# Second attention: one projection job placed ahead of the four transposes of probabilities

## The chip, the cores and the metric

The kernel runs on one core of a Trainium2 chip. The metric is the device time of one execution in microseconds (us). Engines are named as in the profile: PE is TensorE's matmul stream, PEld its weight loads, ACT is ScalarE, DVE is VectorE, POOL is GpSimd, and SP is SyncE, which here only issues DMAs.

## What is computed

Two transformer layers in float32 over 64 sequences of 128 tokens with 128 channels; each layer is a cross-attention on a context of 77 rows and then a mixture of experts. The change lies in the second attention alone, of 16 heads with 64 channels each:

```python
x = x + _L0_xattn_ref(_layernorm(x), ctx_1024, ...)
x = x + _L0_ffn_ref(_layernorm(x), ...)
x = x + _L1_xattn_ref(_layernorm(x), ctx_1024, ctx_1024, mask_BxSxS2_bk1, Wq, Wk, Wv, Wo, bo)
x = x + _L1_ffn_ref(_layernorm(x), ...)

def _L1_xattn_ref(q, k, v, mask, Wq, Wk, Wv, Wo, bo):
    qh, kh, vh = heads_split(q @ Wq), heads_split(k @ Wk), heads_split(v @ Wv)
    dots = jnp.einsum('bhid,bhjd->bhij', qh, kh) * scale
    dots = jnp.where(mask[:, None, :, :], mask_value, dots)
    attn = jax.nn.softmax(dots, axis=-1)
    out = jnp.einsum('bhij,bhjd->bhid', attn, vh)
    return out.transpose(0, 2, 1, 3).reshape(b, n, h * d) @ Wo + bo
```

## The kernel before

The second attention is `fused_attention`. Wq is multiplied into Wk, and Wv into Wo, before the loop, so that each head has one 128x128 matrix for its keys (A) and one for its values (VW). The work is cut into 128 units n: eight heads (half of the 16) of one sequence. Four sequences make a group, so eight units make a group, and four units make a half of it (the same eight heads for four sequences). The loop runs over 128 slots; slot n works on three units at once, on each engine in an order written out by hand:

- PE (from L1247): `scores(n+1)`, the mask and three passes for each of two banks (L1204 and the helper lines L58 to L60); `transposes(n-1)`, four 128x128 transposes of the probabilities into the PSUM bank PT (L1214); the slot's first two projection jobs; `last_transpose(n-1)` (L1219), which takes the remaining 104 columns into the same bank PT and so must wait until ACT has copied the first four out; the other jobs; `values(n-1)` (L1235), five pairs of accumulating matmuls.
- ACT (from L1017): `turned(n-1)`, the copy of PT to SBUF (L1005, 128x512), on which `last_transpose(n-1)` waits; the first job's eviction; `exponential(n+1)` (L999); `turned_rest(n-1)` (L1010, 128 columns), on which the fifth pair of `values` waits; the other jobs' evictions.
- DVE (from L1127): maximum and subtraction of unit n+1 (L1082, L1086), the first job's low part (L1075), statistics, sums and reciprocals (L1092, L1095), the other jobs' low parts.
- POOL: `weigh(n+1)`, the product with the reciprocals (L945). The transposes of a unit come a whole slot later.
- SP: `flatten`, which writes a half's projected values to DRAM (L906) and, when these writes have landed, reads them back in another layout (L915, L917); once in eight slots `inputs` loads the next group's mask and context (L893, L897). All stand in one queue in program order.

A projection job computes, for the next half, the keys of one head ("k", three passes of 308 columns, evicted by ACT at L986 and DVE at L1075) or a third of the values of four heads ("v", three passes of 512 columns, evicted by ACT alone at L993). Jobs take the four PSUM banks R in turn; a job waits until the bank's last user has been evicted.

The lists `fronts[n]` say which jobs a slot has. With n % 4 of 3, 0 and 1 there are four: k, v, k, v (below a **four-job slot**). With n % 4 = 2 there are two: k, k (a **two-job slot**), and once in eight slots (n % 8 = 2) two more behind them: "xt" and "ct", the transposes of the next group's tokens and of its context (L1170, L1175; "ct" waits for the context's load). The last five slots have none. Slots 0 to 122 have jobs: 31 of them are two-job slots and 92 four-job slots; slot 0 has no transposes.

`scores(n+1)` of the first unit of a half stands in a slot with n % 4 = 3, right behind a two-job slot, and waits there until all eight keys of the half are evicted (`wait_released`); the last two of them are the two jobs of the slot before.

Of the kernel before, what the change touches and what calls it, by code (L numbers as in the profile page):

```python
# [55 lines left out]
def passes(nc, out, left, right, start=True, stop=True):  # L56

    nc.tensor.matmul(out, left[0], right[0], start=start, stop=False)  # L58
    nc.tensor.matmul(out, left[0], right[1], start=False, stop=False)  # L59
    return nc.tensor.matmul(out, left[1], right[0], start=False, stop=stop)  # L60
# [682 lines left out]
def fused_attention(nc, const, X, MV, ctx_in, mask_in, wq_t, wk_t, wv_t, wo, bo, VS):  # L743
# [16 lines left out]
    def unit(n):  # L760

        g, s, j = n // 8, n // 4 % 2, n % 4
        return g, s, j, GB * g + j

    fronts = {}
# [29 lines left out]
    with ExitStack() as ctx:  # L795
# [73 lines left out]
        def wait_released(eng, *keys):  # L869

            last = {}
            for key in keys:
                k = place[key]
                last[k % R3] = max(last.get(k % R3, 0), k // R3 + 1)
            for bank, count in last.items():
                eng.wait_ge(ring_done[bank], count)
# [4 lines left out]
        with nc.Block() as block:  # L881
# [79 lines left out]
            @block.scalar  # L961
            def _(act):
                def weights(i):
                    act.wait_ge(made, i + 1)
                    dst = (A if i < 4 else VW)[0][:, i % 4 * 4:i % 4 * 4 + 4, :]
                    nc.scalar.copy(dst.rearrange("p h d -> p (h d)"), R[:, i % R3, :]).then_inc(w_hi, 1)

                def front(key):
                    k = place[key]
                    bank = k % R3  # L970
                    act.wait_ge(ring_full, k + 1)
                    if key[0] == "xt":
                        g = key[1]
                        if g >= 2:
                            act.wait_ge(s_full, 8 * (g - 1))
                        nc.scalar.copy(xT[0][:, g % 2, :], R[:, bank, :]).then_inc(hi_done, 1)
                    elif key[0] == "ct":
                        g = key[1]
                        if g >= 2:
                            act.wait_ge(ring_full, place["v", 2 * (g - 2) + 1, 2, 1] + 1)  # L980
                        nc.scalar.copy(cT[0][:, g % 2, :], R[:, bank, 0:GB * KL]).then_inc(hi_done, 1)
                    elif key[0] == "k":
                        half, h = key[1:]
                        if half >= 2:
                            act.wait_ge(s_full, 4 * (half - 1))
                        nc.scalar.copy(K[0][:, half % 2, :, h * KL:(h + 1) * KL],  # L986
                                       R[:, bank, 0:GB * KL].rearrange("p (b k) -> p b k", k=KL)).then_inc(hi_done, 1)
                    else:
                        half, t, q = key[1:]
                        if half:  # L990
                            act.wait_ge(vs_out[t], 16 * len(PIECES[t]) * half)
                        rows = TROWS[t]
                        nc.scalar.copy(VR[0:rows, t, 512 * q:512 * (q + 1)], R[0:rows, bank, :]  # L993
                                       ).then_inc(ring_done[bank], 1)

                def exponential(n):
                    act.wait_ge(sub_done, n + 1)
                    p = Pm[:, n % PB, :]
                    nc.scalar.activation(p, p, ACT.Exp).then_inc(exp_done, 1)  # L999

                def turned(n):
                    if n >= 2:
                        act.wait_ge(val_done, n - 1)
                    act.wait_ge(pt_full, 2 * n + 1)
                    nc.scalar.copy(PTs[:, n % 2, 0:CH - 1, :].rearrange("p c q -> p (c q)"), PT[:]  # L1005
                                   ).then_inc(pt_done, 1)

                def turned_rest(n):
                    act.wait_ge(pt_full, 2 * n + 2)
                    nc.scalar.copy(PTs[0:LASTROWS, n % 2, CH - 1, :], PT[0:LASTROWS, 0:P]).then_inc(pt_done, 1)  # L1010

                for i in range(8):
                    weights(i)
                for key in fronts[-1]:
                    front(key)
                exponential(0)
                for n in range(NU):  # L1017
                    todo = list(fronts.get(n, ()))
                    if n:
                        turned(n - 1)  # L1020
                    if todo:
                        front(todo.pop(0))
                    if n + 1 < NU:
                        exponential(n + 1)
                    if n:
                        turned_rest(n - 1)
                    for key in todo:
                        front(key)
                turned(NU - 1)
                turned_rest(NU - 1)  # L1030
# [118 lines left out]
            def _(pe):  # L1149
# [11 lines left out]
                def front(key):  # L1161
                    k = place[key]
                    bank = k % R3
                    if k >= R3:
                        pe.wait_ge(ring_done[bank], k // R3)
                    if key[0] == "xt":
                        g = key[1]
                        pe.wait_ge(xn_done, GB * (g + 1))
                        for j in range(GB):
                            last = pe.transpose(R[:, bank, j * P:(j + 1) * P], xn[:, j, :], const.ident[:])  # L1170
                    elif key[0] == "ct":
                        g = key[1]
                        pe.wait_ge(ctx_loaded, 16 * (g + 1))
                        for j in range(GB):
                            last = pe.transpose(R[:, bank, j * KL:(j + 1) * KL], cx[:, j, :], const.ident[0:KL, 0:KL])  # L1175
                    elif key[0] == "k":
                        half, h = key[1:]
                        g, head = half // 2, half % 2 * HH + h
                        if h == 0 and half % 2 == 0:
                            wait_released(pe, ("ct", g))  # L1180
                        last = passes(nc, R[:, bank, 0:GB * KL], [a[:, head, :] for a in A],
                                      [x[:, g % 2, :] for x in cT])
                    else:
                        half, t, q = key[1:]
                        g, rows = half // 2, TROWS[t]
                        head = half % 2 * HH + 4 * q
                        last = passes(nc, R[0:rows, bank, :], [x[:, g % 2, t * P:t * P + rows] for x in cT],
                                      [w[:, head:head + 4, :].rearrange("p h d -> p (h d)") for w in VW])
                    last.then_inc(ring_full, 1)

                def scores(n):
                    g, s, j, b = unit(n)
                    if j == 0:
                        if s == 0:
                            wait_released(pe, ("xt", g))
                            pe.wait_ge(mask_done, g + 1)
                        wait_released(pe, *half_keys(2 * g + s))
                    if n:
                        pe.wait_ge(sub_done, n)
                    x = [x[:, g % 2, j * P:(j + 1) * P] for x in xT]  # L1200
                    for q in range(2):
                        k = [k[:, (2 * g + s) % 2, j, 4 * KL * q:4 * KL * (q + 1)] for k in K]
                        out = S[:, q, 0:4 * KL]
                        pe.matmul(out, const.ident_bf[:], mb[:, g % 2, j, :].unsqueeze(1).to_broadcast([P, 4, KL]),  # L1204
                                  start=True, stop=False)
                        last = passes(nc, out, x, k, start=False)
                    last.then_inc(s_full, 1)
# [39 lines left out]
                for n in range(NU):  # L1247
                    if n + 1 < NU:
                        scores(n + 1)
                    if n:  # L1250
                        transposes(n - 1)
                    todo = fronts.get(n, ())
                    for key in todo[:2]:
                        front(key)
                    if n:
                        last_transpose(n - 1)
                    for key in todo[2:]:
                        front(key)
                    if n:
                        values(n - 1)  # L1260
# [1133 lines left out]
```

## Time and profile before

| what | us |
|---|---|
| median of 3 runs | 2564.97 (2557.15 to 2565.49) |
| the profiled execution | 2576.84 |
| its span, first to last instruction | 2574.7 |
| second attention's loop, from the first scores to the last values | 1196 to 1892 of the span |
| PE busy over the whole span | 2061.1 (80%) |
| DVE busy over the whole span | 1686.8 (66%) |
| ACT busy over the whole span | 1165.7 (45%) |

Times in the trace are counted from the span's start. The profile draws 40 slices of the span; the second attention is slices 19 to 29, where PE is at 9 tenths in nearly all, DVE at 7 to 8 and ACT at 4 to 5. A time row of an instruction gives its start and its duration; what stands in square brackets is the engine's idle time before it and what ended it. Matmuls are pipelined and their ends are modelled, so the distance between two starts says more than a duration.

### The profile page before, as it was taken

The page shows a single profiled execution, that of the slowest core. Times are in us where ns is not written, and L with a number is a line of the kernel's source. Part 1 is how long each engine was busy: PE and PEld are TensorE (multiplying, and loading weights), DVE is VectorE, ACT ScalarE, POOL GpSimd, SP SyncE. Part 2 cuts the span into 40 slices and gives each one's busy share as a digit, 9 for nine tenths or more (in the row PEclk, how much of TensorE's full clock was granted, in tenths as well). Part 3 has the DMA queues.
Part 4 walks back from the last instruction along what each step waited for, and adds up shares of the span by engine and source line. Part 5 has one row for each costly group of instructions (what it writes and reads, how often), then busy time and mean ns, then how long its engine had stood idle before and what let it go on. Part 6 is the DMA issues. An engine that isn't in the chain of part 4 may idle for free. (4 is left out here: it accounts for less than half of the span.)

```text
span 2574.7 us, 38357 instructions
## 1 busy us (share of the span) xinstructions
PE 2061.1 (80%) x12390; PEld 1748.2 (68%) x12390; DVE 1686.8 (66%) x3663; ACT 1165.7 (45%) x2196; POOL 722.3 (28%) x820
## 2 busy tenths in 40 slices
PE   5988988989568899976999999999970008999992
PEld 5988888888356677765888888888850006777771
DVE  6666666665567877764787878787763005777775
ACT  3545545544334444433555555555540005555551
POOL 3212212210413400001222222222244762444441
PEclk9998999988789999997999999999995559999996
DMA  1000000000099400003444444444401116666666
GB/s 30 14 14 7 13 13 7 13 2 1 0 153 188 148 0 0 0 20 79 124 121 122 119 125 127 120 125 124 127 19 38 53 49 214 198 218 205 202 217 196
DMA packets 292328, 228.07 MB, mean 89 GB/s; under 512 B 29973, under 2 KB 269081, under 8 KB 287008
## 3 DMA queue, kind: packets, MB, share of 16 engines
q1 hardware_dynamic: 283104, 209.44, 29.7%
q0 software_dynamic: 9088, 16.94, 1.9%
q8 instruction: 70, 1.15, 0.2%
q14 instruction: 66, 0.54, 0.1%
HBM read 141.87 MB, written 86.27 MB: 89 GB/s over the span
## 5 line engine op out<-in xcount | busy, mean ns | idle before, releaser
L945 POOL TENSOR_TENSOR L_Pm<-L_Pm,L_inv 128x616 f32<-128x616 f32 x128 | 155.8, 1217 | 517.7 <-DVE L_inv L1095 517.7
L2274 ACT ACTIVATE E_G<-E_U,E_B 128x512 f32<-128x512 f32 x256 | 176.6, 691 | 230.8 <-PE E_U L60 229.9
L701 PE MATMUL L_R<-L_V,L_PTs 77*128 77x72 f32 x2048 | 250.0, 276 | 0.0
L701 PEld LDWEIGHTS L_R<-L_V,L_PTs 77*128 77x128 f32 x2048 | 247.7, 195 | 2.8
L1958 POOL DMA_INDIRECT slots_out<-E_YS,E_XI x156 | 167.0, 1070 | 250.0 <-DVE E_YS L1991 207.0
L58 PE MATMUL E_Y<-E_GP,E_W 128*128 128x512 f32 x412 | 176.5, 428 | 47.8 <-DVE E_GP L2250 37.1
L397 POOL CAST L_kbd<-L_kst 32x308 fp32r<-32x308 f32 x256 | 112.4, 439 | 344.9 <-DVE L_kst L529 333.2
L2250 DVE TENSOR_TENSOR E_GP<-E_G,E_GP 128x512 fp32r<-128x512 f32 x256 | 189.3, 739 | 8.8
L1005 ACT COPY L_PTs<-L_PT 128x512 f32<-128x512 f32 x128 | 75.2, 588 | 262.6 <-PE L_PT L1214 262.6
L1976 DVE SCALAR_TENSOR_TENSOR E_G<-E_U,E_BI,E_SL 128x512 f32<-128x512 f32 x156 | 117.2, 751 | 114.9 <-ACT E_SL L2026 93.0
L455 ACT COPY L_PTs<-L_PT 77x512 f32<-77x512 f32 x256 | 138.3, 583 | 98.0 <-PE L_PT L681 95.7
L1235 PEld LDWEIGHTS L_Y<-L_VF,L_PTs 128*128 128x128 f32 (+1 forms) x1280 | 164.1, 194 | 23.4 <-ACT L_PTs L1010 8.4
L1235 PE MATMUL L_Y<-L_VF,L_PTs 128*128 128x128 f32 (+1 forms) x1280 | 172.9, 280 | 4.6 <-ACT L_PTs L1010 4.6
L449 ACT ACTIVATE L_Sm<-L_Sm 128x616 f32<-128x616 f32 x128 | 91.8, 717 | 187.1 <-DVE L_Sm L550 186.8
L1082 DVE TENSOR_REDUCE L_top<-L_S 128x8 f32<-128x616 f32 x128 | 102.3, 799 | 112.5 <-PE L_S L60 112.5
L2026 ACT ACTIVATE E_SL<-E_U,E_BI 128x512 f32<-128x512 f32 x156 | 107.5, 689 | 142.2 <-PE E_U L60 77.5
L2059 PE MATMUL E_T<-ident,E_XI 128*128 128x128 f32 x156 | 24.2, 279 | 181.1 <-DMA E_BI<-L_ffn_bias 181.0
L59 PE MATMUL E_Y<-E_GP,E_W 128*128 128x512 f32 x412 | 164.7, 400 | 0.0
L60 PE MATMUL E_Y<-E_GP,E_W 128*128 128x512 f32 x412 | 164.3, 399 | 0.0
L2248 DVE CAST E_GP<-E_G 128x512 fp32r<-128x512 f32 x256 | 121.6, 475 | 57.4 <-ACT E_G L2274 56.7
L58 PEld LDWEIGHTS E_Y<-E_GP,E_W 128*128 128x128 f32 x412 | 78.3, 190 | 112.1 <-DVE E_GP L2250 51.4
L681 PE MATMUL L_PT<-ident,L_Sm 128*77 128x128 f32 x1024 | 150.8, 295 | 2.8 <-ACT L_Sm L449 2.0
(266 smaller groups left out, 5784.9 us busy)
## 6 DMA issues: line engine op xcount, KB each, us to landing
E_W<-weight_parts SPq DMA_DIRECT2D x39, 1024.0 KB, 5.9
L_VF<-values_flat SPq DMA_DIRECT2D x128, 256.0 KB
E_W<-weight_parts SPq DMA_DIRECT2D x39, 512.0 KB, 6.7
values_flat<-L_VR SPq DMA_DIRECT2D x64, 308.0 KB
slots_in<-E_blank SPq DMA_DIRECT2D x1, 10140.0 KB, 86.9
E_XI<-slots_in SPq DMA_DIRECT2D x39, 260.0 KB, 2.8
E_YI<-slots_out SPq DMA_DIRECT2D x16, 512.0 KB, 6.3
L_VF<-values_flat SPq DMA_DIRECT2D x128, 52.0 KB
```

The costliest lines, as they stand in the source:

```text
L58: nc.tensor.matmul(out, left[0], right[0], start=start, stop=False)
L59: nc.tensor.matmul(out, left[0], right[1], start=False, stop=False)
L60: return nc.tensor.matmul(out, left[1], right[0], start=False, stop=stop)
L455: nc.scalar.copy(PTs[:, st % 2, cc, :], PT[0:KL, cc, :]).then_inc(pt_done, 1)
L681: last = pe.transpose(PT[0:KL, cc, k * P:(k + 1) * P], Sm[:, st % 2, 4 * cc + k, :], const.ident[:])
L701: last = pe.matmul(R[:, bank, k * VW:(k + wide) * VW], PTs[:, st % 2, slot // 4, slot % 4 * P:(slot % 4 + 1) * P], V[:, par, j, head:head ...
L945: nc.gpsimd.tensor_tensor(p, p, inv[:, n % PB].unsqueeze(2).to_broadcast([P, HH, KL]), ALU.mult).then_inc(p_done, 1)
L1235: last = pe.matmul(Y[:, j * P:(j + 1) * P], PTs[0:rows, n % 2, c, :], VF[0:rows, n % FB, c, :], start=False, stop=s == 1 and c == CH - 1, ...
L1958: nc.gpsimd.indirect_dma_start(prep.YD, bass.IndirectOffsetOnAxis(ap=XI[:, i % XB, j, P:P + 1].bitcast(U32), axis=0), YS[i % 2][:, j, :], ...
L2248: nc.vector.tensor_copy(GP[0][:, c % 4, :], G[:, c % 4, :]).then_inc(h_done, 1)
L2250: nc.vector.tensor_tensor(GP[1][:, c % 4, :], G[:, c % 4, :], GP[0][:, c % 4, :].bitcast(F32), ALU.subtract).then_inc(l_done, 1)
L2274: nc.scalar.activation(G[:, c % 4, :], U[:, c % 4, :], ACT.Gelu, bias=B1[:, c:c + 1]).then_inc(g_done, 1)
```

## The change

On PE, a slot's first job (always a "k") moves from behind the four transposes to ahead of them; the second job stays between the transposes and the last transpose. On ACT, the eviction of the first job moves from behind the copy of the transposes to ahead of it. Nothing else moves: the numbering of the jobs and of their banks, DVE's order, POOL's and SP's are as before.

```diff
 (ACT)
                 for n in range(NU):
                     todo = list(fronts.get(n, ()))
+                    if todo:
+                        front(todo.pop(0))
                     if n:
                         turned(n - 1)
-                    if todo:
-                        front(todo.pop(0))
                     if n + 1 < NU:
                         exponential(n + 1)
 (PE)
                     if n + 1 < NU:
                         scores(n + 1)
+                    todo = fronts.get(n, ())
+                    for key in todo[:1]:
+                        front(key)
                     if n:
                         transposes(n - 1)
-                    todo = fronts.get(n, ())
-                    for key in todo[:2]:
+                    for key in todo[1:2]:
                         front(key)
                     if n:
                         last_transpose(n - 1)
```

## Rows read from the trace of the kernel before

**Rows 1.** Windows: us, busy PE, PEld, DVE, ACT, POOL, PEclk, DMA: slots 59, 60, 123-126.

```profile
1528.79:1535.49 6.70, 6.70 (x36) 6.16 (x35) 3.49 (x6) 3.10 (x7) 0.65 (x1) 0.73 0.44 127
1535.49:1540.51 5.02, 5.02 (x37) 4.61 (x35) 3.22 (x6) 2.92 (x7) 0.72 (x2) 1.00 0.51 148
1869.25:1886.25 17.00, 13.15 (x93) 11.04 (x94) 10.44 (x18) 5.83 (x12) 4.35 (x4) 1.00 0.22 65
```

**Rows 2.** Waits of PE, 1205 to 1890: who for whom, us in total, times, longest.

```profile
PE L_R L1175 <- DMA L_cx<-ctx: 24.1, 9, 9.3
PE L_S L1204 <- DVE L_K L1075: 19.9, 22, 1.0
PE L_PT L1219 <- ACT L_PTs L1005: 3.7, 5, 0.7
```

**Rows 3.** Timeline (start, us, engine, line, operation): PE in four-job slot 60.

```profile
1536.62 0.60 PE L1214 MATMUL L_PT<-ident,L_Pm 128*128 128x128 f32 x4
...
1536.98 0.39 PE L58 MATMUL L_R<-L_cT,L_A 128*128 128x308 f32 x1
...
1537.49 0.39 PE L58 MATMUL L_R<-L_VW,L_cT 128*128 128x512 f32 x1
...
1538.18 0.27 PE L1219 MATMUL L_PT<-ident,L_Pm 128*104 128x128 f32 x1
...
1538.43 0.30 PE L59 MATMUL L_R<-L_cT,L_A 128*128 128x308 f32 x1
```

**Rows 4.** Timeline of ACT in the same slot.

```profile
1537.31 0.59 ACT L1005 COPY L_PTs<-L_PT 128x512 f32<-128x512 f32 x1 [2.15 <-PE L_PT L1214]
...
1538.49 0.72 ACT L999 ACTIVATE L_Pm<-L_Pm 128x616 f32<-128x616 f32 x1 [0.27 <-DVE L_Pm L1086]
```

**Rows 5.** Timeline of PE in slot 123, which has no jobs.

```profile
1870.39 0.60 PE L1214 MATMUL L_PT<-ident,L_Pm 128*128 128x128 f32 x4
1871.72 0.32 PE L1219 MATMUL L_PT<-ident,L_Pm 128*104 128x128 f32 x1 [0.73 <-ACT L_PTs L1005]
1871.87 1.08 PE L1235 MATMUL L_Y<-L_VF,L_PTs 128*128 128x128 f32 x8
```

**Rows 6.** Timeline of slot 0: jobs straight behind scores, no transposes.

```profile
1200.17 0.30 PE L58 MATMUL L_R<-L_cT,L_A 128*128 128x308 f32 x1
...
1200.59 0.39 PE L58 MATMUL L_R<-L_VW,L_cT 128*128 128x512 f32 x1
...
1200.79 0.42 ACT L986 CAST L_K<-L_R 128x308 fp32r<-128x308 f32 x1 [1.08 <-PE L_R L60]
```

**Rows 7.** Timeline: from two-job slot 66 to slot 67.

```profile
1572.27 0.29 PE L1204 MATMUL L_S<-L_mb,ident_bf 128*128 128x308 bf16 x1 [0.74 <-DVE L_K L1075]
...
1572.52 0.47 DVE L1070 TENSOR_TENSOR L_cT<-L_R,L_cT 128x308 fp32r<-128x308 f32 x1
```

**Rows 8.** Timeline of PE: starts of slots 3, 66, 74 and 123.

```profile
1224.94 0.47 PE L1204 MATMUL L_S<-L_mb,ident_bf 128*128 128x308 bf16 x1
...
1566.87 0.30 PE L1204 MATMUL L_S<-L_mb,ident_bf 128*128 128x308 bf16 x1
...
1608.69 0.30 PE L1204 MATMUL L_S<-L_mb,ident_bf 128*128 128x308 bf16 x1
...
1869.25 0.30 PE L1204 MATMUL L_S<-L_mb,ident_bf 128*128 128x308 bf16 x1 [0.97 <-DVE L_K L1075]
```

**Rows 9.** Timeline: starts of slots 36 and 56, a half's first write on SP.

```profile
1403.44 0.30 PE L1204 MATMUL L_S<-L_mb,ident_bf 128*128 128x308 bf16 x1
...
1404.80 0.75 SPq L906 DMA_DIRECT2D values_flat<-L_VR  x2
...
1509.41 0.30 PE L1204 MATMUL L_S<-L_mb,ident_bf 128*128 128x308 bf16 x1
...
1514.13 0.75 SPq L906 DMA_DIRECT2D values_flat<-L_VR  x2
```

## The prediction

> **What bounds the kernel now.** I read the waits of the second attention first, then PE's timeline slot by slot, then ACT's beside it, and last the slots that differ from the rule. PE's waits there name few things [rows 2]: 24.1 us for the context's load, nine times; 19.9 us for the last low part of a key, 22 times; 3.7 us for ACT's copy, at `last_transpose`, five times. Nothing waits for POOL's probabilities: the four transposes come a slot after them and stand in no row of this view. A four-job slot has no gap at all: its transposes, jobs and last transpose follow one another [rows 3], so there PE is the bound, and any hole that is put into its stream lengthens the slot. A two-job slot is another matter: behind it the next half's scores wait for the chain through ACT's exponential and DVE's sums to the last key's low part, 0.74 us in slot 66 and 0.97 us before slot 123 [rows 7, 8]. There PE has that much to spare.
>
> The place to look at is the last transpose. It writes the bank that ACT must first copy out. In a slot without jobs it is seen waiting: transposes at 1870.39, last transpose at 1871.72, so 1.33 us is the shortest way from the one to the other, through ACT's copy [rows 5]. In a four-job slot the way is 1.56 us (1536.62 to 1538.18) because two jobs stand between [rows 3]; the copy is covered with 0.23 us to spare.
>
> **The change, part by part.** It adds and removes no instruction. *The key job ahead of the transposes on PE.* Between transposes and last transpose one job is left, the "v". Its three passes take 0.69 us (1537.49 to 1538.18), the transposes 0.36 (1536.62 to 1536.98) [rows 3]. One thing moves with it: a key job takes 0.51 us behind the transposes [rows 3] but 0.42 straight behind scores (1200.17 to 1200.59) [rows 6], so 0.09 us of the transposes' tail falls on whatever follows them, and will now fall on the "v". The way becomes 0.36 + 0.09 + 0.69 = 1.14 us where ACT's copy needs 1.33. So the last transpose waits at least 1.33 - 1.14 = 0.19 us. Queued behind it on PE are two jobs, the values and the next scores, and for those wait ACT, DVE and POOL: the whole slot moves.
>
> After a wait the stream also starts up worse. Behind a last transpose that had waited the next matmul starts 0.15 us later [rows 5]; in a four-job slot the second pass of the next job starts 0.25 us behind the last transpose (1538.18 to 1538.43) [rows 3]. A pass in a key job takes 0.42 / 3 = 0.14, so behind a wait that second pass comes at 0.15 + 0.14 = 0.29, or at 0.15 + 0.23 = 0.38 if the first pass is drawn out by 0.09 as behind the transposes. That adds 0.04 to 0.13. A four-job slot thus loses between 0.19 and 0.32 us; I take the middle, 0.25, near 0.19 + 0.04.
>
> *The eviction first in ACT's slot.* ACT idles 2.15 us before the copy now [rows 4]. The key's eviction can start 0.20 us behind its last pass (1200.59 to 1200.79) [rows 6], which is 0.20 behind the start of the transposes; it takes 0.42 and is over at 0.62. The copy starts 0.69 behind the transposes' start (1536.62 to 1537.31) [rows 3, 4]. So the eviction hides in ACT's idle time and costs nothing; were its start as late as the copy's own, it would hold the copy up, which is a rival below. The exponential behind them waits for DVE's subtraction [rows 4]: the slot's first 0.42 us of eviction have left its place, so it isn't delayed either. DVE takes the key's low part behind the subtraction as before.
>
> *Waits that the job is moved past.* The first key of a new group needs the context's low part: DVE starts it at 1572.52 and takes 0.47 us, 0.72 us into slot 67 [rows 7]; the job comes at the end of the scores, 1.13 us into the slot (1535.49 to 1536.62 in slot 60) [rows 1, 3]. The cover is 0.4 us; were it gone, each of 15 such slots would lose what is missing. No DMA changes its place in SP's queue.
>
> *Two-job slots.* The last transpose comes 0.42 us later there (the job ahead of it), since even before it was held by ACT's copy. The spare 0.74 us and more [rows 7] takes that in: cost nothing.
>
> *Sum.* Of 92 four-job slots, slot 0 has no transposes: 91 x 0.25 = 23 us, with ends 91 x 0.19 = 17 and 91 x 0.32 = 29.
>
> *What is given back.* Slots 66 to 73 are eight undisturbed ones: 41.82 us. Fifteen such periods are 627.3 us; slots 3 to 122 took 644.3 [rows 8]. The 17 us are the waits for the context [rows 2] and slots at the low clock behind some of them: slot 59 took 6.70 us with a granted clock of 0.73, that is part at 1.2 GHz and part at 2.4 [rows 1]. Some 15 of these can go (slot 3, at the low clock, follows the start-up's wait of 9.3). The context's load stands on SP behind a half's first write, and two four-job slots lie between that and the job that needs it: with 0.5 us more time there, eight waits shrink by 4 us together. More may go: SP falls behind PE. A half's first write starts 1.36 us after the slot's end in one place and 4.72 us five halves later [rows 9], 0.67 per half; three longer slots add 0.75 us to each half, which stops that. I take the middle of 4 and 15, some 9 us.
>
> Net: +23 - 9 = **+14 us**. Against the profiled execution that is 2576.8 + 14 = 2591; it lies 11.9 us above the median of the runs, and I apply the difference to the median: 2565 + 14 = **2579 us**.
>
> **The Trainium skill on clocks.** The row first: in slots 123 to 126 PE stood still 3.85 of 17.00 us, in holes of 0.73 us and less, and the granted clock stayed at 1.00 [rows 1, 5]. The Trainium skill ("TensorE: Matmul & The Clock Gate", section "A second HAM failure mode: psum-queue depth-cycling") says that many small idle times between groups of matmuls can make the clock swing between its two levels. By that rule this change would cost more than its holes, as the last rival has it; the trace disagrees for holes three times as long as those that I expect.
>
> **Rivals.**
> 1. *The stall goes into SP's slack.* Lower end of the stall (17) and everything given back (15): +2 us, 2567, no change that can be measured. For it speaks SP's falling behind [rows 9]; against it that the load's waits are few and the larger ones partly come from single slow transfers.
> 2. *Faster: the last transpose isn't held.* If ACT's copy now ends earlier relative to the "v" job, the hole is nothing and only the gain is left: with all 15 us of context waits and cold slots gone, 2550; even then the longer slots that free them are missing, so less is likely. It decides at a stall of 0.16 us per slot (15 / 91). Against it stands the 1.33 us [rows 5], which holds whatever stands in between.
> 3. *ACT's slot is too tight.* If the key's eviction starts 0.33 us behind its last pass instead of 0.20 (0.69 less the transposes' own 0.36 [rows 3, 4]), it ends at 0.75 and holds the copy 0.06 us; with the upper stall, 91 x 0.38 = 35, less 4: +31, 2596.
> 4. *The clock drops.* If one four-job slot per period ran as slot 59 did, each would cost 6.70 - 5.02 = 1.68 us more than slot 60 took [rows 1], 15 of them 25 us on top of the forecast: 2604.
>
> **How the numbers follow.** The forecast (stall between its ends, part given back; 2570 to 2592) has 0.71, rival 1 0.16, rival 2 0.04, rival 3 0.05, rival 4 0.04. A measurement of this kernel tells about 0.3% (7.7 us) from no change. Slower by more than that: nearly all of the forecast, rivals 3 and 4, 0.78; within it: rival 1 and the edge of the forecast, 0.17; faster: 0.05. The range 2566 to 2592 takes in rival 1 and the forecast's own ends.
>
> **What would show it.** In the trace after: a wait of `last_transpose` for ACT's L1005 in some 90 four-job slots, last transpose 1.33 us behind the transposes, four-job slots near 5.27 us instead of 5.02, two-job slots unchanged, fewer and shorter waits for the context, and ACT's eviction of the first key ahead of the copy with a small gap before the copy. I am wrong if four-job slots still run without a hole, if the copy starts more than 0.69 us behind the transposes, or if the low clock spreads.

## The result and the profile after

The changed kernel takes 2578.14 us (median of 14 runs, 2567.76 to 2581.52); the kernel before, run beside it, 2560.12 (14 runs, 2553.15 to 2565.49). The ratio is 1.0067, 95% interval 1.0054 to 1.0080: 18 us slower. The two profiled executions tell much less: 2579.79 us after against 2576.84 before, 3 us apart.

PE's slot 60 after, from the timeline, with ACT's rows and one of PEld's beside it (start, us, engine, line, operation, and in brackets the idle time before it); it answers to [rows 3, 4]:

```profile
1531.81 0.30 PE L1204 MATMUL L_S<-L_mb,ident_bf 128*128 128x308 bf16 x1
...
1532.94 0.30 PE L58 MATMUL L_R<-L_cT,L_A 128*128 128x308 f32 x1
...
1533.37 0.60 PE L1214 MATMUL L_PT<-ident,L_Pm 128*128 128x128 f32 x4
1533.57 0.42 ACT L986 CAST L_K<-L_R 128x308 fp32r<-128x308 f32 x1 [1.86 <-PE L_R L60]
1533.72 0.48 PE L58 MATMUL L_R<-L_VW,L_cT 128*128 128x512 f32 x1
...
1534.04 0.40 PE L59 MATMUL L_R<-L_VW,L_cT 128*128 128x512 f32 x1
1534.06 0.59 ACT L1005 COPY L_PTs<-L_PT 128x512 f32<-128x512 f32 x1
1534.27 0.40 PE L60 MATMUL L_R<-L_VW,L_cT 128*128 128x512 f32 x1
...
1534.69 0.13 PEld L1219 LDWEIGHTS L_PT<-ident,L_Pm 128*104 128x104 f32 x1 [0.47 <-ACT L_PTs L1005]
1534.70 0.32 PE L1219 MATMUL L_PT<-ident,L_Pm 128*104 128x128 f32 x1
1534.77 0.39 PE L58 MATMUL L_R<-L_cT,L_A 128*128 128x308 f32 x1
...
1535.00 0.30 PE L59 MATMUL L_R<-L_cT,L_A 128*128 128x308 f32 x1
...
1537.10 0.30 PE L1204 MATMUL L_S<-L_mb,ident_bf 128*128 128x308 bf16 x1
```

From the transposes (1533.37) to the last transpose (1534.70) it is 1.33 us, the figure of the slot without jobs [rows 5]. The last pass of the value job starts at 1534.27 and the pass before it 0.23 earlier, so by that distance the job is done streaming at 1534.50 and PE then stands still for 0.20 us. No bracket on a PE row says so: the row of that pass is drawn 0.40 us long, to 1534.67, and covers all but 0.03 of the hole. The row of the weight load for the last transpose does say it: PEld stood idle for 0.47 us, until ACT's copy. All 91 four-job slots that have transposes show 1.28 to 1.34 us from the first transpose to the last; before, they showed 1.54 or more. The slot takes 5.29 us (1531.81 to 1537.10), where it took 5.02 [rows 1].

PEld's wait for ACT's copy and PE's waits from 1205 to 1890 after, the latter to be held against [rows 2] (us in total, times, longest):

```profile
PEld L_PT L1219 <- ACT L_PTs L1005: 65.7, 126, 1.0
...
PE L_S L1204 <- DVE L_K L1075: 19.9, 30, 1.0
PE L_PT L1219 <- ACT L_PTs L1005: 12.4, 35, 0.7
PE L_R L1175 <- DMA L_cx<-ctx: 7.3, 1, 7.3
PE L_Y L1235 <- ACT L_PTs L1010: 0.9, 4, 0.2
```

PEld's same wait before:

```profile
PEld L_PT L1219 <- ACT L_PTs L1005: 4.8, 5, 1.0
```

The eight waits for the context in the middle of the loop are gone; one is left, at the start. PE's 35 waits for ACT's copy are those of two-job slots and of slots without jobs; not one of the 91 four-job slots is among them, for the reason just seen. They stand in PEld's row: 126 waits are these 35 and the 91. Its 65.7 us are not the price of the holes: in slot 60 PEld idled for 0.47 us and PE for 0.20.

The starts of slots 3 and 123 after, as in [rows 8], and the window of the loop (us, busy PE, PEld, DVE, ACT, POOL, PEclk, DMA):

```profile
1222.53 0.47 PE L1204 MATMUL L_S<-L_mb,ident_bf 128*128 128x308 bf16 x1
...
1872.86 0.30 PE L1204 MATMUL L_S<-L_mb,ident_bf 128*128 128x308 bf16 x1 [0.97 <-DVE L_K L1075]
```

```profile
1205.00:1890.00 685.00, 641.41 (x4315) 543.03 (x4314) 515.79 (x1146) 373.37 (x834) 181.82 (x155) 0.99 0.44 121
```

Slots 3 to 122 take 650.3 us against 644.3 before: +6.0, so in these two executions 16 of the 22 us that the holes cost came back.

### The profile page after: what moved, and what is told of

It reads as the page before. It is cut to its first block and busy times, and to the rows that moved or that the text cites. A ratio compares the mean times of both kernels' runs of the same rounds, so it can differ in the third digit from the quotient of the medians.

```text
span 2577.7 us, 38356 instructions
## 1 busy us (share of the span) xinstructions
PE 2070.9 (80%) x12389; PEld 1733.4 (67%) x12390; DVE 1689.4 (66%) x3663; ACT 1176.6 (46%) x2196; POOL 722.8 (28%) x820
## 5 line engine op out<-in xcount | busy, mean ns | idle before, releaser
L986 ACT CAST L_K<-L_R 128x308 fp32r<-128x308 f32 x256 | 107.9, 422 | 261.4 <-PE L_R L60 261.4
L1235 PEld LDWEIGHTS L_Y<-L_VF,L_PTs 128*128 128x128 f32 (+1 forms) x1280 | 162.2, 192 | 16.7 <-issue 7.7
```

Of the source, the lines that this page charges most:

```text
L1235: last = pe.matmul(Y[:, j * P:(j + 1) * P], PTs[0:rows, n % 2, c, :], VF[0:rows, n % FB, c, :], start=False, stop=s == 1 and c == CH - 1, ...
```

## The experiments

All stand against the kernel before (2556 to 2560 us in the same sets of runs). "Loop" is the time of slots 3 to 122 in the profile of the kernel; slots are in us.

| kernel | median us | ratio, 95% interval | loop | four-job slot | two-job slot |
|---|---|---|---|---|---|
| before | 2556 to 2560 | 1 | 644.3 | 5.03 | 5.38 |
| changed | 2578.1 | 1.0067, 1.0054 to 1.0080 | 650.3 | 5.28 | 5.38 |
| E1 PE's order alone | 2582.0 | 1.0098, 1.0065 to 1.0131 | 654.3 | 5.28 | 5.44, 5.60 |
| E2 ACT's order alone | 2599.5 | 1.0172, 1.0142 to 1.0202 | 674.8 | 5.54 | 5.38 |
| E3 one job ahead, two between | 2559.1 | 0.9988, 0.9963 to 1.0014 | 630.7 | 5.03 | 5.38 |
| E6 two jobs ahead, none between | 2646.0 | 1.0344, 1.0292 to 1.0396 | 717.6 | 5.96 | 5.55 |
| E4 before, context early | 2547.2 | 0.9965, 0.9946 to 0.9984 | 632.5 | 5.03 | 5.38 |
| E5 changed, context early | 2568.3 | 1.0040, 1.0025 to 1.0056 | 649.2 | 5.28 | 5.38 |
| E8 as E4, SP's writes ahead | 2539.3 | 0.9939, 0.9916 to 0.9961 | 627.3 | 5.03 | 5.38 |
| E11 as E8, changed order | 2571.5 | 1.0037, 1.0013 to 1.0062 | 649.5 | 5.28 | 5.38 |
| E7 as E4, keys early | 2548.4 | 0.9963, 0.9937 to 0.9989 | 632.2 | 5.03 | 4.25 to 5.9 |
| E9 as E8, keys early | 2518.8 | 0.9853, 0.9829 to 0.9878 | 597.1 | 5.03 | 4.25, 4.49 |
| E10 before, profiled again | 2565.1 | 1.0013, 0.9988 to 1.0039 | 637.3 | 5.03 | 5.38 |

The four-job figure is that of the usual slot; those with n % 8 = 1 are 0.86 us longer (the bias in `values`), in E7 by 0.86 to 2.5. Where two figures stand for two-job slots, 5.44 and 4.49 are those that also hold the "xt" and "ct" jobs.

**E1, PE's order alone.** ACT copies first, as before.

```diff
 (ACT, against the changed kernel)
-                    if todo:
-                        front(todo.pop(0))
                     if n:
                         turned(n - 1)
+                    if todo:
+                        front(todo.pop(0))
```

> PE's order as in the changed kernel (first key job ahead of the transposes), ACT's order as before (copy of the transposes first, then the first key's eviction). Theory, that the hole in front of the last transpose is 1.33 us less the 1.14 us that are left between, and that the eviction hides in ACT's idle time: the same as the changed kernel, last transpose 1.33 us behind the transposes, four-job slots 5.28 us, about +18 us over the kernel before. Rival, that the eviction ahead of the copy makes part of the hole: four-job slots shorter than 5.28 (5.22 if it held the copy 0.06 us) and a smaller loss, some +12 us.

Four-job slots are 5.28 us, so ACT's eviction takes no part in the hole, and the rival (a smaller loss) falls. But "the same as the changed kernel" isn't right for the profiled loop either: two-job slots grew to 5.44 and 5.60 us, 4 us in the loop. Slot 62 shows how, in rows of ACT, DVE and PE:

```profile
1541.55 0.59 ACT L1005 COPY L_PTs<-L_PT 128x512 f32<-128x512 f32 x1 [2.35 <-PE L_PT L1214]
1542.03 0.42 ACT L986 CAST L_K<-L_R 128x308 fp32r<-128x308 f32 x1
1542.34 0.73 ACT L999 ACTIVATE L_Pm<-L_Pm 128x616 f32<-128x616 f32 x1
...
1542.48 0.48 DVE L1075 TENSOR_TENSOR L_K<-L_R,L_K 128x308 fp32r<-128x308 f32 x1 [0.22 <-ACT L_K L986]
...
1544.89 0.29 PE L1204 MATMUL L_S<-L_mb,ident_bf 128*128 128x308 bf16 x1 [1.12 <-DVE L_K L1075]
```

The key's eviction is late, DVE waits 0.22 us for it in the chain that ends in the next half's scores, and the exponential has lost the gap of 0.17 us that stood before it in the changed kernel. Once the job is ahead on PE, the eviction belongs ahead on ACT. The times alone don't show it: the intervals of E1 and of the changed kernel overlap.

**E2, ACT's order alone.** PE as before.

```diff
 (PE, against the changed kernel)
-                    for key in todo[:1]:
-                        front(key)
                     if n:
                         transposes(n - 1)
-                    for key in todo[1:2]:
+                    for key in todo[:2]:
                         front(key)
```

> ACT's order as in the changed kernel, PE's as before (transposes, key, value job, last transpose). Theory: the copy of the transposes now has to stand behind the eviction of a key that PE makes only after the transposes. The key's last pass ends 0.36 + 0.51 = 0.87 us behind the transposes' start, its eviction starts 0.20 later, the copy 0.31 behind that, at 1.38 instead of 0.69; the last transpose is held until 1.38 + 0.64 = 2.02 instead of coming at 1.56. Four-job slots 5.02 + 0.46 + 0.05 = 5.53 us, 91 of them +46 us, less 5 to 15 that the context's waits give back: +31 to +41 us. Rival, that ACT's order is of no account because ACT is idle for half of the time: within 5 us of the kernel before.

Slot 60:

```profile
1532.84 0.60 PE L1214 MATMUL L_PT<-ident,L_Pm 128*128 128x128 f32 x4
...
1533.91 0.42 ACT L986 CAST L_K<-L_R 128x308 fp32r<-128x308 f32 x1 [2.52 <-PE L_R L60]
1534.22 0.59 ACT L1005 COPY L_PTs<-L_PT 128x512 f32<-128x512 f32 x1
...
1534.87 0.32 PE L1219 MATMUL L_PT<-ident,L_Pm 128*104 128x128 f32 x1 [0.30 <-ACT L_PTs L1005]
```

The copy starts 1.38 us behind the transposes, the last transpose comes at 2.03, within a hundredth of what was expected; the loss of some 42 us lies just above the 31 to 41 expected. On an engine that is idle for half of the time, an order still costs if an instruction is put behind one that cannot run yet.

**E3, the cover restored.** The first job stays ahead, and the third moves in between.

```diff
 (PE, against the changed kernel)
-                    for key in todo[1:2]:
+                    for key in todo[1:3]:
                         front(key)
                     if n:
                         last_transpose(n - 1)
-                    for key in todo[2:]:
+                    for key in todo[3:]:
```

> The changed kernel, but with two jobs (value and key) instead of one between the four transposes and the last one; the first key stays ahead of them and ACT's order is the changed one. Theory: between the transposes and the last transpose lie 0.36 + 0.09 + 0.69 + 0.42 = 1.56 us, more than the 1.33 that ACT's copy needs, so no last transpose is held in a four-job slot, these take 5.02 us again and the time is that of the kernel before, within 0.3%. Rival, that the job ahead of the transposes itself costs (a later start of the copy, ACT's eviction in front of it): four-job slots stay longer than 5.1 us and at least half of the 18 us remains.

No last transpose is held in four-job slots: 1.57 us after the transposes, as expected. Slot 27:

```profile
1352.48 0.60 PE L1214 MATMUL L_PT<-ident,L_Pm 128*128 128x128 f32 x4
...
1354.05 0.27 PE L1219 MATMUL L_PT<-ident,L_Pm 128*104 128x128 f32 x1
```

The 18 us are gone (ratio 0.9988), though ACT's order is still the changed one: the loss is the missing job between transposes and last transpose, not the job in front and not the eviction. E3's profiled loop, at 630.7, is shorter than the kernel before's because this execution waited for the context only twice in its middle; it is the slots that compare.

**E6, the hole at full size.** Both front jobs ahead (`todo[:2]` in front of `transposes`, nothing behind).

> The changed kernel with both jobs of the slot's front (key and value) ahead of the transposes and none between them and the last one. Theory: the last transpose always waits the full 1.33 us, so a four-job slot is 1.13 scores + 0.42 + 0.69 jobs + 1.33 + the rest of 2.39 us = 5.96 us, 91 x 0.93 = 85 us; two-job slots have the exponential held some 0.14 us by the later copy, 31 x 0.14 = 4. Together about +85 to +90 us over the kernel before. Rival, that the clock falls with holes of a microsecond in every slot: slots of more than 6.5 us and over +130 us.

PE and ACT in slot 59:

```profile
1555.58 0.60 PE L1214 MATMUL L_PT<-ident,L_Pm 128*128 128x128 f32 x4
1556.27 0.59 ACT L1005 COPY L_PTs<-L_PT 128x512 f32<-128x512 f32 x1 [0.76 <-PE L_PT L1214]
...
1556.90 0.32 PE L1219 MATMUL L_PT<-ident,L_Pm 128*104 128x128 f32 x1 [0.73 <-ACT L_PTs L1005]
```

Again 1.32 us from transposes to last transpose; four-job slots take 5.96 us as expected, and the kernel +86 us. From 1300 to 1800 its granted clock (behind the busy times of PE, PEld, DVE, ACT and POOL) is 1.00 in spite of a hole in every four-job slot:

```profile
1300.00:1800.00 500.00, 431.08 (x2920) 369.29 (x2920) 350.24 (x783) 248.35 (x567) 123.17 (x105) 1.00 0.40 111
```

**E4 and E5, no wait for the context.** The context of a group is loaded half a group earlier on SP; E4 has the order of before, E5 the changed one.

```diff
 (SP; the load of cx, with its wait, becomes context(g))
                 inputs(0)
+                context(0)
+                context(1)
 ...
                     if n % 8 == 0 and n // 8 + 1 < NG:
                         inputs(n // 8 + 1)
+                    if n % 8 == 4 and n // 8 + 2 < NG:
+                        context(n // 8 + 2)
```

> The kernel before, with the context of a group loaded half a group earlier on SP (the second group's at the start), so that no job waits for it. Theory, that the timed executions hold fewer of these waits than the profiled one of the kernel before: in the profile no wait for the context is left and the loop is some 27 us shorter than in that profile (15 in the middle, 12 at the start), while the time falls by less, some 12 to 18 us, because most of what is left to gain is at the start. Rival, that the timed executions wait as the profiled one did: the time falls by 27 us too.

> The changed kernel with the same early load of the context. With no wait for the context in either kernel nothing can be given back, so the difference to the kernel before with the early load is the holes alone: 91 x 0.25 = 23 us (five sixths of the four-job slots being 5.28 instead of 5.02, the rest longer by as much), in the times and in the profiles alike. Rival, that part of a hole is taken up elsewhere in the loop: 18 us or less, as without the early load.

E4 gains 10 us in the times, less than either theory expected. In the profile nothing waits for the context, yet its loop is 632.5 us (1216.85 to 1849.35), 5 above fifteen periods of 41.82; ACT there waits for the buffer that SP's writes empty (a row of ACT's waits from 1205 on), and slot 111 ran partly at the low clock. E5's loop is 649.2, fifteen undisturbed periods of its own.

```profile
ACT L_VR L999 <- DMA values_flat<-L_VR: 17.5, 18, 1.8
```

The starts of slots 3 and 123, E4's and E5's:

```profile
1216.85 0.29 PE L1210 MATMUL L_S<-L_mb,ident_bf 128*128 128x308 bf16 x1 [1.02 <-DVE L_K L1081]
...
1849.35 0.30 PE L1210 MATMUL L_S<-L_mb,ident_bf 128*128 128x308 bf16 x1 [0.97 <-DVE L_K L1081]
```

```profile
1206.70 0.29 PE L1210 MATMUL L_S<-L_mb,ident_bf 128*128 128x308 bf16 x1 [0.48 <-DVE L_K L1081]
...
1855.88 0.30 PE L1210 MATMUL L_S<-L_mb,ident_bf 128*128 128x308 bf16 x1 [0.97 <-DVE L_K L1081]
```

In the times E5 is 21.1 us above E4, near the 23 of the holes alone; in the profiled loops it is 16.7, not the 23 expected there too, for E4's loop still had 5 us to give. E8 and E11 test that.

**E8 and E11, SP out of the way.** E4 and E5 with the write of the next third of values issued ahead of the reads of the one before.

```diff
 (SP; flatten's first half becomes written(), its wait and its reads become read())
+                owed = []
+                def flatten(half, t):
+                    written(half, t)
+                    if owed:
+                        read(*owed.pop())
+                    owed.append((half, t))
```

> The kernel before with the early load of the context, and on SP the write of the next third of values issued ahead of the reads of the third before, so that SP no longer sits through each write's landing before it issues the next. Theory: PE's own slots (41.8 us for eight) set the time here, so only what was left of waits for transfers goes, some 5 us in the profile (632.5 to 627 for slots 3 to 122) and less in the times: 2540 to 2547. Rival, that SP was not behind: no change.

> The changed order of PE and ACT on top of the kernel with the early context and SP's writes ahead of its reads, in which no transfer is waited for. Theory, that nothing can be given back there: the difference to that kernel (2539.3 us) is the holes alone, 91 x 0.25 = 23 us: 2562, and slots 3 to 122 take 649 instead of 627.3 in the profile. Rival, that some 5 us of the holes are taken up in any case: 2557.

Again the starts of slots 3 and 123, E8's and E11's:

```profile
1205.51 0.29 PE L1221 MATMUL L_S<-L_mb,ident_bf 128*128 128x308 bf16 x1 [0.97 <-DVE L_K L1092]
...
1832.80 0.30 PE L1221 MATMUL L_S<-L_mb,ident_bf 128*128 128x308 bf16 x1 [0.97 <-DVE L_K L1092]
```

```profile
1214.02 0.29 PE L1221 MATMUL L_S<-L_mb,ident_bf 128*128 128x308 bf16 x1 [0.43 <-DVE L_K L1092]
...
1863.51 0.30 PE L1221 MATMUL L_S<-L_mb,ident_bf 128*128 128x308 bf16 x1 [0.97 <-DVE L_K L1092]
```

Here no engine but SP waits for a transfer, and the loops are 627.3 us, the forecast's fifteen undisturbed periods, and 649.5: the changed order costs 22.2 us, 0.247 for each of the 90 four-job slots among them. The times say 32 us between the two, more than the 23 expected, but they are from different sets of runs; as a difference of their ratios to the kernel before it is 1.0037 - 0.9939 = 0.0098, 25 us, with intervals of 6 us on either side. So the profiled loops show that no part is given back where nothing can be, and the times don't speak against it.

**E10, the kernel before profiled again.** No edit.

> The kernel before, unchanged, for a second profile of it. Its first profile came from an execution of 2576.8 us, where its timed executions run 2546 to 2572. Theory, that the waits for the context vary from one execution to the next and the first profile caught many: slots 3 to 122 take 628 to 640 us instead of 644.3, with fewer than eight waits for the context in the middle of the loop, and the execution takes 2550 to 2568 us. Rival, that recording the profile brings the waits about: again some 644 us and eight or more waits.

The loop took 637.3 us (1219.42 to 1856.67), and PE's waits for the context came to 19.1 us in nine (us in total, times, longest):

```profile
PE L_R L1175 <- DMA L_cx<-ctx: 19.1, 9, 8.5
```

So the waits are there again, eight in the middle, though the loop lost 10 us to them where it had lost 17. "Fewer than eight" was wrong, the rest held. How much of them an execution without a profile has, no run here shows directly. E8 bounds it: without these waits it is 17 us faster in the times (its ratio allows 10 to 21). In profiles E8 saves 17 us in the loop and 10 at the start (slots 0 to 2) against the first profile of the kernel before, 10 and 9 against the second. By estimate, then, the timed executions held 7 or 8 us of it in the loop, if the start cost them as much as in the profiles.

**E7 and E9, a version that beats both.** In two-job slots the second key is evicted ahead of the exponential on ACT, and its low part made ahead of the sums on DVE; E7 on top of E4, E9 on top of E8.

```diff
 (ACT)
+                    if n % 4 == 2 and todo:
+                        front(todo.pop(0))
                     if n + 1 < NU:
                         exponential(n + 1)
 (DVE)
-                    for key in todo[:1]:
+                    first = 2 if n % 4 == 2 else 1
+                    for key in todo[:first]:
                         front(key)
 ...
-                    for key in todo[1:]:
+                    for key in todo[first:]:
                         front(key)
```

> The kernel before with the early load of the context, and in two-job slots the second key evicted ahead of the exponential on ACT and ahead of the statistics and sums on DVE; PE's order as before. Theory, that two-job slots are set by the chain from the exponential through the sums to the last key's low part, and not by PE: the next half's scores find the keys ready, two-job slots fall from 5.38 us to 4.3 to 4.6, 31 x 0.8 to 1.1 = 25 to 33 us under the kernel before with the early load, some 2517. Rival, that DVE, with sums and reciprocals now later, holds the next slot's softmax and the gain is given back: within 10 us of that kernel.

> As the kernel with the keys evicted early in two-job slots, and SP's writes ahead of the reads. Theory, that with early keys the two-job slots are short and the loop was then held by SP's chain of writes and reads (two-job slots between 4.25 and 5.9 us from one to the next): with that chain loosened they are all 4.3 to 4.6 us and the time falls by 20 to 30 us against the kernel with the writes ahead alone, to some 2515 to 2525. Rival, that DVE's later sums hold them: little change, 2540 to 2548.

E7 missed: some two-job slots fell to 4.25 us, others rose as far as 5.9, and the time is E4's. The waits of SP and of ACT from 1205 on, E7's first and E9's second, are these:

```profile
SPq L917 <- DMA values_flat<-L_VR: 422.6, 94, 6.9
...
ACT L_VR L999 <- DMA values_flat<-L_VR: 87.2, 60, 3.1
```

```profile
SPq L907 <- ACT L_VR L1010: 200.6, 57, 7.3
SPq L919 <- DMA values_flat<-L_VR: 41.5, 32, 1.8
```

In E7 SP sat 422.6 us waiting for its writes to land, no more than in E4 (427.5), but now against shorter slots: ACT waited 87.2 us, 60 times, for the buffer that these writes empty, where it had waited 17.5 in E4. The copies queued behind it on ACT came late, and PE with them. In E9 SP waits 41.5 us for landings, ACT none, and SP waits for ACT to hand it values instead. Then all two-job slots are 4.25 or 4.49 us and the kernel takes 2518.8 us, 1.5% under the kernel before and 20 under E8. The transfers had been a second bound just behind PE, and that, not DVE's later sums, is where E7's gain went: E9 has the same order on DVE.

## Why the prediction was right, point by point

**The hole.** 1.33 us from transposes to last transpose was taken from slots without jobs and held in the changed kernel and in E6. The way that is left was put at 1.14: the transposes took 0.35 (1533.37 to 1533.72), the value job's first pass 0.32 instead of 0.23, the 0.09 of the transposes' tail, and with the other two passes the job ends at 1534.50, 1.13 behind. The restart was put at 0.29 to 0.38; the second pass comes 0.30 behind the last transpose (1534.70 to 1535.00). That this met the lower end is partly luck: the next pass starts 0.07 behind the last transpose, not 0.15, and the second 0.23 behind that, not the 0.14 of the lower end; the two errors cancel. Together 0.25 us per four-job slot, forecast 0.25, measured 0.247. E3 shows that this is the cause: with the cover back, the loss is gone.

**ACT.** The eviction starts 0.20 us behind the transposes' start, ends at 0.62, and the copy starts at 0.69 (1533.57, 1533.99, 1534.06), as forecast; rival 3 didn't happen. That moving the eviction costs nothing was right; what I hadn't seen is that leaving it behind would cost 4 us in the loop, as E1's profile shows.

**Two-job slots.** 5.38 us before and after; the 0.42 us by which their last transpose comes later went into the wait for the last key, as forecast. Ahead of slot 67 that wait was 0.74 [rows 7] and is now, in PE's timeline:

```profile
1569.85 0.29 PE L1204 MATMUL L_S<-L_mb,ident_bf 128*128 128x308 bf16 x1 [0.31 <-DVE L_K L1075]
```

**What is given back: the term that was mis-sized.** I put 9 us between 4 and 15. In the profiled pair it was 16 (the loop rose by 6.0 where holes cost 22), in the times 23 - 18 = 5. The mechanism was right: with longer slots SP no longer falls behind, and its first write of a half starts 0.51 us after the slot's end (1531.81 to this row) where it had slipped to 4.72 [rows 9]:

```profile
1532.32 0.75 SPq L906 DMA_DIRECT2D values_flat<-L_VR  x2
```

How the waits went shows in slot 58, which starts at 1520.32 before and at 1521.16 after. Rows of the kernel before come first:

```profile
1522.32 0.45 SPq L897 DMA_DIRECT2D L_cx<-ctx  x1
...
1526.03 0.75 PE L1175 MATMUL L_R<-ident,L_cx 77*128 77x77 f32 x4 [2.49 <-DMA L_cx<-ctx]
```

```profile
1517.79 0.45 SPq L897 DMA_DIRECT2D L_cx<-ctx  x1
...
1524.64 0.43 PE L1175 MATMUL L_R<-ident,L_cx 77*128 77x77 f32 x4
```

Before, SP issued the load 2.00 us after the slot's start, after, 3.37 us ahead of it. In all nine waits of the first profile PE went on 3.1 to 4.0 us behind the issue. So the large waits are late issues and not the slow transfers that I held against rival 1, and the term wasn't eight waits shortened by 0.5 us each: with SP caught up, every one in the middle was gone.

What was wrong is the size for the timed executions. The profile before came from an execution of 2576.8 us, 17 above the median of the later runs, and its loop had 17 us of such waits and of slots at the low clock behind them; a second profile, of an execution of 2564 us, had 10. I had noted that the profile lay above the median and applied the whole difference nonetheless. The waits vary from one execution to the next, and I should have taken less than the profile shows. The forecast's +14 against a median of 2565 met 2578 closely also because the median of the kernel before came out 5 us lower; as a difference, +14 stands against +18 (14 to 20 by the interval).

**The sign that I said to look for.** I expected a wait of `last_transpose` in some 90 four-job slots of the waits view. PE's row of that wait lists none of them. The sign is there all the same, in PEld's row: 5 waits before, 126 after. On PE itself the hole shows as a distance between starts.

**Clock.** The last rival didn't happen: 0.99 over the changed loop, and 1.00 in E6 with holes of 0.73 us in every four-job slot. In the changed kernel's profile the low clock is in slots 2 and 3 alone, at the wait of 7.3 us at the start. The rule of the Trainium skill ("TensorE: Matmul & The Clock Gate", section "A second HAM failure mode: psum-queue depth-cycling") doesn't bite with the holes of these two kernels. In the other profiles of this loop the low clock stood in or behind some of the slots with waits for the context of 1.7 us and more, but for one slot: E4's slot 111, where PE had waited 0.83 and 0.96 us in the slot before and nothing waited for the context. Its window (read as the window above):

```profile
1784.62:1791.21 6.59, 6.59 (x36) 6.06 (x37) 3.69 (x8) 3.17 (x7) 1.29 (x2) 0.74 0.39 114
```

Why the clock fell there and not in E6, no run here shows.

## What to carry to other kernels

Where one engine fills a buffer twice in a row and another must empty it in between, count the work that stands between the two fills: it has to last as long as the round trip (here 1.33 us), and a job taken out of that place costs what is missing, in every turn. Move the second engine's step together with the first one's, even where it looks idle. And before a wait seen in one profile is booked as something to win back, see whether the timed executions have it: a profile that lies above the median may hold more of it than they do.

## What was not expected of the hardware

A hole of 0.20 us on PE left at most 0.03 us of idle time on PE's own rows, since the row of a 512-column pass is drawn 0.40 us long where the next one starts 0.23 us later; distances between starts showed it, and so did PEld's idle time ahead of the weight load that had to wait. And the same kernel's loop, the same instruction for instruction, lost 17 us to waits for one load and what follows them in one profiled execution and 10 in another, with eight such waits in the middle each time.
